# FP4 weights of a fused layer rounded during the scan loop on ScalarE and GpSimd, and the tail reordered by sequence

## What was changed

The weights are rounded by another formula that ScalarE and GpSimd share: two halves squared onto a grid in bfloat16 (ScalarE, at items 7 and 8), a constant added (items 13 and 15), four quarters added to the grid (GpSimd, at items 14, 16, 17, 18) and subtracted from it (items 19, 24, 26, 28). VectorE's three steps are gone. The rescaling on GpSimd stands right behind the loop, and the transposes and ScalarE's copies stand ahead of the products of unit 1, in banks of PSUM that are free there. In the tail every engine's list is reordered: the norms and products of units 1 and 2 come ahead of sequence 0's end of the time mix, and `quantise_x(0)` now runs in one piece behind all three time mixes. The inverse of unit 0 is made in two halves, the last batch of two items is summed one by one, the last `read` on VectorE comes ahead of `clamp(0)`, and `silu(2)` ahead of `h_grid(0)`.

```diff
...
 X_STEPS = 7
...
 SQ_SCALE = (2.0 ** 22 / 6.0) ** 0.5
...
 VEC_QUOTIENTS = (3,)
+W_HALF, W_QUARTER = WQN // 2, WQN // 4
+W_GRIDS = {7: 0, 8: 1, 13: 2, 15: 3}
+W_SUMS = {14: 0, 16: 1, 17: 2, 18: 3}
+W_DIFFS = {19: 0, 24: 1, 26: 2, 28: 3}
...
 N0 = NI // NSEQ
-BATCHES = [[i, i + 1] for i in range(0, NI, 2)]
+BATCHES = [[i, i + 1] for i in range(0, NI - 2, 2)] + [[NI - 2], [NI - 1]]
 BATCH_OF = [b for b, items in enumerate(BATCHES) for _ in items]
...
 A_BANK, B_BANK = (7, 0, 2), (4, 1, 3)
-V_BANK, V_COL = (Y_BANK[0], A_BANK[1], A_BANK[2]), (0, SEQ, SEQ)
+V_BANK = (Y_BANK[0], Y_BANK[1], Y_BANK[0])
+WG_BANK, WU_BANK, WD_BANK = B_BANK[1], B_BANK[2], A_BANK[0]
 G_BANK, UP_BANK = (7, 4, 0, 2), (5, 6, 1, 3)
...
         wn = sb("wn", [P, WQN])
-        wp = sb("wp", [P, WQN])
+        wgrid = sb("wgrid", [P, WQN], BF16)
+        base = sb("base", [P, 1])
...
+            nc.gpsimd.memset(base[:, :], SQ_BASE).then_inc(base_ok, 1)
...
                                         ALU.mult).then_inc(h_s[t], 1)
+            def weights_on_grid(q):
+                c = slice(q * W_QUARTER, (q + 1) * W_QUARTER)
+                pool.wait_ge(w_grid, 3 + q // 2)
+                nc.gpsimd.tensor_tensor(wn[:, c], wn[:, c], wgrid[:, c], ALU.add).then_inc(w_pool, 1)
+            def weights_rounded(q):
+                c = slice(q * W_QUARTER, (q + 1) * W_QUARTER)
+                pool.wait_ge(w_pool, 2 + q)
+                nc.gpsimd.tensor_tensor(wn[:, c], wgrid[:, c], wn[:, c], ALU.subtract).then_inc(w_pool, 1)
...
                 c, b = slice(begin, end), slice(begin // QB, end // QB)
-                pool.wait_ge(w_steps, 6)
-                nc.gpsimd.tensor_tensor(wn[:, c], wn[:, c], wp[:, c], ALU.subtract).then_inc(w_pool, 1)
-                pool.wait_ge(w_pool, 4 if begin else 2)
+                pool.wait_ge(w_pool, 9)
                 nc.gpsimd.tensor_tensor(blocks(wq[:, c]), blocks(wn[:, c]), spread(wsc[:, b]), ALU.mult).then_inc(w_pool, 1)
...
                     lowest(1)
+                if i in W_SUMS:
+                    weights_on_grid(W_SUMS[i])
+                if i in W_DIFFS:
+                    weights_rounded(W_DIFFS[i])
                 if i == N0 + 4:
...
                     rsqrt(1, 0, sq2, rs2)
-            numerator(0)
-            gated(0)
+            back_on_scales(0, WGU)
+            back_on_scales(WGU, WQN)
             rsqrt(0, 1, sq1, rs1)
...
             rsqrt(1, 1, sq2, rs2)
-            rsqrt(2, 0, sq3, rs3)
             rsqrt(1, 2, sq2, rs2)
-            back_on_scales(0, WGU)
+            numerator(0)
+            gated(0)
             numerator(1)
             gated(1)
+            rsqrt(2, 0, sq3, rs3)
             numerator(2)
...
             rsqrt(2, 2, sq3, rs3)
-            back_on_scales(WGU, WQN)
             normalise_h(0)
...
                                               scale=cst[:, C_1MK + i:C_1MK + i + 1]), f'mix {2 * i + 1}')
-            def gate_up_weights():
-                for o, b, name, n in ((wgT, UP_BANK[0], 'wgT', 5), (wuT, G_BANK[0], 'wuT', 6)):
-                    act.wait_ge(p_prep, n)
-                    step(nc.scalar.activation(o[:, :], bank[b][:, 0:FF], ACT.Copy, scale=-1.0 / TIE_DOWN), name)
+            def weights_grid(step_no):
+                h = step_no % 2
+                c = slice(h * W_HALF, (h + 1) * W_HALF)
+                if step_no < 2:
+                    act.wait_ge(w_pool, 1)
+                    nc.scalar.activation(wgrid[:, c], wn[:, c], ACT.Square, scale=SQ_SCALE).then_inc(w_grid, 1)
+                else:
+                    act.wait_ge(w_grid, 1 + h)
+                    act.wait_ge(base_ok, 1)
+                    nc.scalar.activation(wgrid[:, c], wgrid[:, c], ACT.Identity, bias=base[:, :]).then_inc(w_grid, 1)
+            def gate_weights():
+                act.wait_ge(p_prep, 5)
+                step(nc.scalar.activation(wgT[:, :], bank[WG_BANK][:, 0:FF], ACT.Copy, scale=TIE_DOWN ** -2), 'wgT')
+            def up_weights():
+                act.wait_ge(p_prep, 6)
+                step(nc.scalar.activation(wuT[:, :], bank[WU_BANK][:, 0:FF], ACT.Copy, scale=TIE_DOWN ** -2), 'wuT')
             def down_weights():
...
                 for j, (_, n) in enumerate(FCH):
-                    step(nc.scalar.activation(wdT[0:n, j, :], bank[A_BANK[1]][0:n, j * P:(j + 1) * P], ACT.Copy,
-                                              scale=-1.0 / TIE_DOWN), f'wdT {j}')
+                    step(nc.scalar.activation(wdT[0:n, j, :], bank[WD_BANK][0:n, j * P:(j + 1) * P], ACT.Copy,
+                                              scale=TIE_DOWN ** -2), f'wdT {j}')
             def y_out(u):
...
+            def key_first(u):
+                s, c = UNITS[u][0], cols(u)
                 act.wait_ge(kc_ok, u + 1)
...
                 prep(i)
+                if i in W_GRIDS:
+                    weights_grid(W_GRIDS[i])
                 if i == N0 + 4:
...
             x2_out(0)
+            gate(0)
             key(0)
-            key_value_first(0)
             y_out(1)
             y_out(2)
-            gate(0)
+            key_first(0)
             squares1(1)
             squares1(2)
+            key_value_first(0)
             squares2(1)
-            squares3(0)
             squares2(2)
             x2_rows(1)
-            x3_rows(0)
+            gate_weights()
             x2_out(1)
             x2_rows(2)
+            up_weights()
             x2_out(2)
+            down_weights()
             key(1)
+            key_first(1)
             key_value_first(1)
...
             key(2)
+            key_first(2)
             key_value_first(2)
             gate(2)
+            squares3(0)
+            x3_rows(0)
+            squares3(1)
             x_grid(0)
-            squares3(1)
-            gate_up_weights()
             x3_rows(1)
...
             xq_out(1)
-            down_weights()
+            silu(2)
             h_grid(0)
...
             h_grid(1)
-            silu(2)
             silu(3)
...
                 dve.wait_ge(w_steps, 1)
-                nc.vector.tensor_scalar(wsc[:, :], wam[:, :], 1.0 / 6.0, 1e-12, ALU.mult, ALU.max).then_inc(w_steps, 1)
+                nc.vector.tensor_scalar(wsc[:, :], wam[:, :], TIE_DOWN / 6.0, TIE_DOWN * 1e-12, ALU.mult, ALU.max).then_inc(w_steps, 1)
                 dve.wait_ge(w_steps, 2)
...
                                         ALU.mult).then_inc(read_v, 1)
-            def rounded_weights(step):
-                if step == 0:
-                    dve.wait_ge(w_pool, 1)
-                    nc.vector.tensor_single_scalar(wp[:, :].bitcast(I32), wn[:, :].bitcast(I32), EXP_MASK,
-                                                   ALU.bitwise_and).then_inc(w_steps, 1)
-                if step == 1:
-                    dve.wait_ge(w_steps, 4)
-                    nc.vector.tensor_scalar(wp[:, :], wp[:, :], 1.0, MAGIC, ALU.max, ALU.mult).then_inc(w_steps, 1)
-                if step == 2:
-                    dve.wait_ge(w_steps, 5)
-                    nc.vector.scalar_tensor_tensor(wn[:, :], wn[:, :], HALF_DOWN, wp[:, :], ALU.mult,
-                                                   ALU.add).then_inc(w_steps, 1)
...
                 dve.wait_ge(v_mm, u + 1)
-                nc.vector.tensor_tensor(kv[s][:, c], kc[s][:, c], bank[V_BANK[u]][:, V_COL[u]:V_COL[u] + c.stop - c.start],
+                nc.vector.tensor_tensor(kv[s][:, c], kc[s][:, c], bank[V_BANK[u]][:, 0:c.stop - c.start],
                                         ALU.mult).then_inc(kv_ok, 1)
...
                 nc.vector.tensor_tensor(wk[s][:, c], kce[s][:, c], sk[s][:, c], ALU.add).then_inc(wk_ok, 1)
+            def first_half_inverse():
+                dve.wait_ge(wk_ok, 1)
+                nc.vector.reciprocal(rec[0][:, 0:P], wk[0][:, 0:P]).then_inc(rec_half, 1)
             def inverse(u):
-                s, c = UNITS[u][0], cols(u)
+                s, c = UNITS[u][0], cols(u) if u else slice(P, SEQ)
                 dve.wait_ge(wk_ok, u + 1)
...
                 dve.wait_ge(rec_ok, u + 1)
+                if u == 0:
+                    dve.wait_ge(rec_half, 1)
                 dve.wait_ge(o1_ok, u + 1)
...
                 if i == NI - 1:
-                    clamp(0)
                     if i in VEC_READS:
                         read(i)
+                    clamp(0)
                 if i == N0 + 6:
...
             key_value(0)
+            key_value_scan(0)
             denominator(0)
-            key_value_scan(0)
+            first_half_inverse()
+            fourier_rows(1)
+            fourier_rows(2)
             inverse(0)
-            rounded_weights(0)
-            time_mix(0)
-            fourier_rows(1)
-            rounded_weights(1)
-            fourier_rows(2)
-            rounded_weights(2)
-            quantise_x(0, 0, 4)
             clamp(1)
...
             key_value_scan(1)
+            time_mix(0)
             inverse(1)
...
             time_mix(2)
+            quantise_x(0, 0, 4)
```

(57 more changed lines are left out.)

## The program it belongs to

```python
# x: [16, 256, 128]; every sublayer is x = layernorm(x + f(x)), no affine part
# 1. selective scan, state h[b, 128, 32] over 256 steps, float32
h = exp(A * dt_t) * h + (dt_t * x_t) * b_t ;  y_t = sum_n h * c_t + D * x_t
# 2. Fourier mix: real(ifft(fft(x) @ w)) + bias      (a 128x128 matrix, made in the kernel)
# 3. RWKV time mix: k, v, r from x and x shifted by one step
kc = exp(min(k, 60)); kv = kc * v
out = sigmoid(r) * (dconv(kv) / (dconv(kc) + 1e-8)) @ Wo.T    # dconv: decayed sum over time
# 4. FFN, weights 352x128, 352x128, 128x352
def fp4(x):                                   # blocks of 16 along the last axis
    scale = max(abs(block)) / 6
    return nearest_of([0, .5, 1, 1.5, 2, 3, 4, 6])(abs(x / scale)) * sign(x) * scale
h = silu(fp4(x) @ fp4(w_gate).T) * (fp4(x) @ fp4(w_up).T)
y = fp4(h) @ fp4(w_down).T
```

## The kernel as it stood

| | us |
|---|---|
| time, median of 3 | 112.97 (112.74 to 113.24) |
| the profiled execution's own time | 113.54 |
| span of its slowest core (core 3) | 111.7 |
| spans of the eight cores | 110.0 to 111.7 |
| granted TensorE clock, by core | 0.933 to 1.000 |

### Profiler output for the unedited kernel

One profiled execution on the slowest core, in us unless ns is written; L12 is line 12 of the kernel. 1 busy time (PEld: TensorE's weight loads), 2 busy tenths in 40 slices (PEclk: granted clock), 3 DMA queues, 4 the chain that ended last, 5 costly groups with the idle time before them and its releaser, 6 DMA issues.

```text
span 111.7 us, 1729 instructions; the slowest of 8 cores (110.0 to 111.7 us)
## 1 busy us (share of the span) xinstructions
PE 84.1 (75%) x537; PEld 50.9 (46%) x537; DVE 95.4 (85%) x155; ACT 65.4 (59%) x199; POOL 73.7 (66%) x100
## 2 busy tenths in 40 slices
PE   5979968685896499875388784974795997795960
PEld 4746845251752265421123252650782555345760
DVE  5379999999999799999999999985889979779700
ACT  4269748929978356873852633724438685345471
POOL 3504438999999856869987684399934570734751
PEclk9999999999679958999955799999999999999998
DMA  3992220000111100000000000000000000000011
GB/s 94 224 245 92 51 54 0 0 6 9 41 35 26 35 3 6 0 0 0 0 0 0 0 6 0 0 0 0 3 0 0 0 0 3 6 0 0 0 47 47
DMA packets 3081, 2.89 MB, mean 26 GB/s; under 512 B 512, under 2 KB 2688, under 8 KB 3072
## 3 DMA queue, kind: packets, MB, share of 16 engines
q1 hardware_dynamic: 3072, 2.78, 9.7%
HBM read 1.73 MB, written 0.26 MB: 18 GB/s over the span
## 4 chain that ended last, share of the span: by engine, by line
DVE 41%; POOL 20%; issue 14%; PE 12%; ACT 6%; SPq 3%; DMA 2%; POOLq 1%; DVEq 0%
DVE hh L830 12%; PE bank L1047 10%; DVE bank L822 9%; POOL pp L357 6%; SPq L297 3%; POOL rstd L367 2%; DVE bank L930 2%; POOL wn L414 2%; POOL hn L385 2%; POOL ve L365 2%; DMA du<-part 2%; DVE xsc L926 2%; DVE ham L949 1%; DVE hv L945 1%; POOL part L328 1%
## 5 line engine op out<-in xcount | busy, mean ns | idle before, releaser
L357 POOL TENSOR_TENSOR pp<-hh,crep 128x512 f32<-128x512 f32 x31 | 39.1, 1272 | 11.1 <-DVE hh L830 10.0
L830 DVE TENSOR_TENSOR_SCAN hh<-av,bank 128x512 f32<-128x512 f32 x32 | 38.5, 1207 | 0.0
L483 ACT ACTIVATE av<-bank,asc 128x255 f32<-128x255 f32 x64 | 26.5, 471 | 16.9 <-PE bank L1047 16.8
L1047 PE MATMUL bank<-du,sel 128*128 128x256 bf16 x104 | 20.4, 311 | 10.0 <-DVE hh L830 8.1
L822 DVE TENSOR_TENSOR bank<-bank,brep 128x512 f32<-128x512 f32 x32 | 21.6, 677 | 0.9 <-PE bank L1047 0.7
L1047 PEld LDWEIGHTS bank<-du,sel 128*128 128x128 bf16 x104 | 8.6, 107 | 23.6 <-DVE hh L830 13.7
L1047 PE MATMUL bank<-idle 128*128 128x512 bf16 (+1 forms) x57 | 14.4, 389 | 1.2 <-DVE idle L753 1.2
L1047 PE MATMUL bank<-pp,first 128*32 128x256 f32 x128 | 11.5, 439 | 1.5 <-DVE pp L839 1.5
L1047 PEld LDWEIGHTS bank<-idle 128*128 128x128 bf16 x57 | 6.2, 111 | 5.0 <-DVE idle L753 1.2
L1047 PE MATMUL bank<-x2T,wmix 128*128 128x128 f32 (+1 forms) x36 | 6.4, 321 | 2.1 <-ACT x2T L602 2.1
L1047 PE MATMUL bank<-part,selp 128*128 128x256 bf16 x48 | 5.7, 273 | 1.6 <-DVE hh L830 1.2
(11 more groups left out here) (165 smaller groups left out, 168.3 us busy)
## 6 DMA issues: line engine op xcount, KB each, us to landing
du<-part SPq DMA_DIRECT2D x24, 32.0 KB, 1.9
mat<-in_mats SPq DMA_DIRECT2D x1, 640.0 KB, 8.3
wq<-in_wq SPq DMA_DIRECT2D x1, 560.0 KB, 6.9
first<-in_first SPq DMA_DIRECT2D x1, 269.0 KB, 2.7
out_rows<-yo SPq DMA_DIRECT2D x4, 64.0 KB, 1.6
first<-in_first SPq DMA_DIRECT2D x1, 222.0 KB, 3.0
```

The costliest lines, as they stand in the source:

```text
L357: nc.gpsimd.tensor_tensor(seqs(pp[i % NH][:, :]), seqs(hh[i % NH][:, :]), slots(crep, i), ALU.mult).then_inc(read_g, 1)
L483: ins = nc.scalar.activation(a[:, k, 1:SEQ], dt[:, k, 1:SEQ], ACT.Exp, scale=asc[:, g:g + 1])
L830: nc.vector.tensor_tensor_scan(hh[i % NH][:, :], av[i % NB][:, :], bank[U_BANK[i % NU_BANK]][:, :], 0.0, ALU.mult, ALU.add).then_inc(state ...
L1047: return nc.tensor.matmul(o, lhsT, rhs, start=start, stop=stop, **kw)
```

## Forecast, written ahead of the run

VectorE was taken to set the loop's pace (its drive and scan) and to bind behind it. Gains of 0.4 to 1.0 plus 1.0 us, less a little for later reads, took about 1.7 off 112.97: 111.2 us, range 109.2 to 113.2.

## Measured

Change in run time: -0.76%.

The change took the kernel from 113.0 us (112.66 to 113.61) to 112.49 us (111.03 to 114.3), both medians of 15; the ratio is 0.9924, 95% interval 0.9898 to 0.9951. The forecast was 111.2 us, so less than half of the forecast gain came. The profiled execution of the change was one of its best: 111.34 us, with 109.5 us on its slowest core. In twelve of the other fourteen the slowest core had 110.3 to 111.0 us and the time was 112.08 to 112.78 us. The time is the span of the slowest core plus 1.8 us in both kernels (113.54 to 111.7 before, 111.34 to 109.5 after).

The account below looks back on a forecast made before the run.

Parts of the forecast that it names:

- The loop keeps its length; GpSimd's slack takes the eight quarter operations: In the loop: eight operations of about 0.75 us, 6 us in all, fit GpSimd's 11.1 us of idle; length unchanged.
- VectorE binds behind the loop, and the last time mix ends earlier: Behind the loop: VectorE binds despite losing its rounding steps; the last time mix ends near 85.5 instead of 87.68 us.
- The quantisation of sequence 0, all behind the time mixes, gives most of that back, leaving 0.4 to 1.0 us: After the last time mix: seven steps, about 3.0 us, ending near 88.5 not 88.94 us; gain 0.4 up to 1 us.
- The third silu ahead of the grid operation is worth 1.0 us: In the FFN: the earlier silu removes VectorE's 1.00 us of idle ahead of the third hidden tile.
- The rescaling collides with VectorE's scans: Behind the loop: GpSimd's 1.50 us rescaling stands ahead of unit 1's norm and beside VectorE's scans of sequence 0.
- Sum, 1.7 us off the time: Whole kernel: 0.4 to 1.0 plus 1.0 us, less a little for later reads, about 1.7 us off 112.97.
- The strongest way to the other side: In the loop: GpSimd's lag passes 1 us, VectorE stalls, sequence 1's norms are late; about 113.8 us; slower 0.12.

## Review

### Why the prediction missed: the work removed was priced right, the clock of TensorE was left out

The main cause. The change shortens the tail by 1.74 us on a core whose TensorE clock stays full, from 38.12 to 36.38 us; but it leaves TensorE a pause of 2.05 us just ahead of the products of sequence 1 in the time mix, which it has also put on the path. (The tail is counted from the start of the last scan of the loop to the end of VectorE's last operation.) On some of the eight cores the granted clock then falls to 0.50 (1.2 instead of 2.4 GHz) ahead of these products, the two groups of them take 2.08 and 3.78 us instead of 1.16 and 2.05, and the tail of such a core is 38.0 to 38.1 us, as two cores of one traced execution show. The time is that of the slowest core, so one such core in eight takes nearly all of the tail's gain; what is left is that the slowest core of the old kernel had lost time in the loop as well (up to 1.3 us to a lower clock there). The median fell by only 0.5 us (ratio 0.9924, interval 0.9898 to 0.9951). With seven dummy matmuls in the pause and nothing else changed, all eight tails were 36.36 to 36.41 us and the kernel took 111.62 us against 113.27, 1.65 us less, ratio 0.9849 (0.9812 to 0.9885).

The Trainium skill, "TensorE: Matmul & The Clock Gate", Part 1, says that the array runs at half its clock unless it has been busy lately. The traces agree: the drop came behind the pause of 2.05 us, not on every core, and it came in no tail of eight where the pause was filled.

Step by step:

- *The loop keeps its length; GpSimd's slack takes the eight quarter operations.* Right. They took 0.72 us each (forecast 0.75), GpSimd's idle ahead of its reads went from 11.1 to 5.3 us, and the loop is 56.0 us at full clock in both kernels.
- *VectorE binds behind the loop, and the last time mix ends earlier.* Right in direction, and more than thought: counted from the last scan it ended 17.9 us later at full clock, against 20.3 before, 2.5 us earlier where 2.2 was forecast.
- *The quantisation of sequence 0, all behind the time mixes, gives most of that back, leaving 0.4 to 1.0 us.* Right. With the third silu put back the tail at full clock was 37.44 us, 0.68 us under the 38.12 of before.
- *The third silu ahead of the grid operation is worth 1.0 us.* Right inside the change: putting it back cost 1.06 us of tail at full clock, and the kernel took 113.86 us, 0.5% more than the kernel before. Alone in the old kernel it gave 0.3 us of tail and no measurable time (ratio 0.9983, 0.9954 to 1.0012): in its trace the third tile's products waited 0.78 us for the weights' copies, and a rounding step on VectorE that started behind GpSimd's quotient took 1.02 instead of 0.53 us.
- *The rescaling collides with VectorE's scans.* Right: a scan of 256 steps took 1.09 us beside it and 0.68 alone, and the two rescalings together 3.07 us, where 1.50 and 0.79 were measured before; the quotient of sequence 0, now clear of it, took 0.43 instead of 1.51 us.
- *Sum, 1.7 us off the time.* This step failed. The sum is that of one core at full clock (measured 1.74 us), and it was carried over to the slowest of eight. The old order could bear a slow TensorE: its tails were 38.11 to 38.13 us whatever the clock did, and even with its dummy matmuls around the time mix taken out, when the clock of all eight cores fell behind the loop, six tails did not change, two grew by 0.6 us, and the time stayed the same (ratio 0.9992). The new order, in which VectorE waits for the products, can't. The change takes out the dummy matmuls that stood there, and the prediction gave neither that nor the clock a price. The measured 112.49 us lies inside the stated range of 109.2 to 113.2 us, but the range has no term for what put it there, so that is luck.
- *The strongest way to the other side was GpSimd's lag in the loop.* It was not the risk: no stall of VectorE for GpSimd appeared there. The risk was the clock, and it ate gain without turning it.

What stays open: which cores fall and when. All had the same pause; in two profiled executions of the same kernel none and two of the eight cores had the drop ahead of the first group of products, while five in each had a later one that left this group at 1.16 to 1.22 us and lengthened the tail by 0.15 to 0.45 us. That the untraced executions near 112.5 us owe it to the same drop is inferred from their slowest core's span, 110.3 to 111.0 us, against 110.6 us on the two cores that were traced with it. With the pause filled the slowest core of most executions was still at 109.2 to 110.5 us, and no trace shows why.

### What to carry to other kernels

When a reorder takes work off the engine that binds, ask which engine's operations come onto the path instead, and whether anything now keeps TensorE busy just ahead of them: the half clock behind a pause of 2 us cost up to 1.7 us here, and seven dummy matmuls gave them back. On eight cores price the slowest core, not the profiled one: if a drop of the clock hits one core in eight, the kernel pays it. The value of moving one operation depends on its surroundings: the same move of a silu was worth 1.06 us with the weights' work out of the way and 0.3 us without.

### What the runs showed of the hardware

- The same 16 float32 products of 128 columns took 2.05 us at a granted clock of 1.00 and 3.78 us at 0.50; the clock of a core can fall while that of a neighbour with the same pause of 2.05 us stays at 1.00 (spans of 110.6 and 109.2 us in one execution).
- VectorE operations with two inputs from SBUF were held while GpSimd ran such an operation: a scan of 256 steps took 1.09 instead of 0.68 us. GpSimd's can be held too; in one pair it was the operation that started second: a rounding step of 352 columns that started 0.13 us ahead of GpSimd's quotient took 0.53 us and the quotient 1.04; in the kernel with the silu moved alone it started 0.16 us behind, took 1.02 us, and the quotient 0.78. The Trainium skill, "VectorE: DVE Perf Modes", section "Two Vector instructions with no wait between them", names what VectorE's second SBUF input is read through as shared with GpSimd; the traces agree. In the loop, where VectorE's drive and scan take one input from PSUM, they kept their 0.68 and 1.21 us beside GpSimd's work.
